# Sign products first in the last three visits, and a last cell with split gates, in a four-layer graph kernel

### What does this kernel compute?

```python
def gru_cell(x, h, w_ih, w_hh, b_ih, b_hh):
    gi = x @ w_ih.T + b_ih
    gh = h @ w_hh.T + b_hh
    ir, iz, inn = jnp.split(gi, 3, axis=1)
    hr, hz, hn = jnp.split(gh, 3, axis=1)
    r = jax.nn.sigmoid(ir + hr)
    z = jax.nn.sigmoid(iz + hz)
    n = jnp.tanh(inn + r * hn)
    return (1.0 - z) * n + z * h
...
node_support = jnp.concatenate([(A_node > 0).astype(h.dtype) @ h, (A_node < 0).astype(h.dtype) @ h], axis=1)
edge_output = gru_cell(node_support, h, w_ih_e, w_hh_e, b_ih_e, b_hh_e)
edge_support = gat(h, A_node, A_edge, W_gat, a_gat)
node_output = gru_cell(edge_support, h, w_ih_n, w_hh_n, b_ih_n, b_hh_n)
return d_edge[:, None] * edge_output + d_node[:, None] * node_output
```

### Which lines change?

Signs lead or alternate with products in the last three visits, and in the visit behind which a flag is read; the last but one cell stands one visit earlier, and its transposes cover all eight node tiles, so that the state is transposed there for the last cell too. In the last cell the scores stand between products, ScalarE takes the copy of the sums, and edge gates, state gates and node gates are three products, read and passed through tanh in two halves.

```diff
-CELL_AT = [5, 9, 13, 17, 21, 25, 29, 33]
+CELL_AT = [5, 9, 13, 17, 21, 25, 29]
+LAST_BUT_ONE = LAST_CELL - 1
...
+        EL = cnt_sb[:, :].rearrange("p (g c) -> p g c", g=G // 2)
...
+        def node_bank(g):
+            return (even[:, 0:HALF], odd[:, 0:HALF], mid[:, 0:HALF], mid[:, HALF:SB])[g - CELLS[LAST_CELL][1]]
...
             def cell_inputs(u):
                 p, g0, g1 = CELLS[u]
                 pe.wait_ge(eh_built, u + 1)
-                for g in range(g0, g1):
+                for g in range(g0, G if u == LAST_BUT_ONE else g1):
...
+            def state_gates(g, into):
+                nc.tensor.matmul(into[:, D:4 * D], ET[:, g, :], w_rest[:, 0:3 * D],
+                                 start=False, stop=True, skip_group_check=True).then_inc(edges_made, 1)
+            def node_gates(g, into):
+                nc.tensor.matmul(into[:, 0:4 * D], EL[:, g - CELLS[LAST_CELL][1], :], w_rest[:, 3 * D:7 * D],
+                                 start=True, stop=True, skip_group_check=True).then_inc(gates_made, 1)
...
                     vis = IN_SWEEP[5][done]
+                    if done >= len(IN_SWEEP[5]) - 3:
+                        break
...
+                    if vis.n == EXTRA_AFTER:
+                        sign_sums_may_begin(p, first)
+                        last_sign_product(vis, p, 0, first)
+                        last_product(vis, p, 0, first)
+                        last_sign_product(vis, p, 1, first)
+                        last_sign_product(vis, p, 2, first)
+                        last_product(vis, p, 1, first)
+                        last_sign_product(vis, p, 3, first)
+                        last_product(vis, p, 2, first)
+                        last_product(vis, p, 3, first)
+                    else:
+                        for q in range(Q):
+                            last_product(vis, p, q, first)
+                        for u, at in enumerate(CELL_AT):
+                            if done == at + 1:
+                                cell_gates(u)
+                        if p == LAST_CELL and first:
+                            cell_scores(LAST_BUT_ONE)
+                            turn_last_sums(LAST_BUT_ONE)
+                        sign_sums_may_begin(p, first)
+                        for q in range(Q):
+                            last_sign_product(vis, p, q, first)
...
+            before, but_one, end = IN_SWEEP[5][-3:]
+            for q in range(Q):
+                last_sign_product(before, LAST_CELL, q, False)
+                last_product(before, LAST_CELL, q, False)
+                if q == 2:
+                    cell_inputs(LAST_BUT_ONE)
+            cell_gates(LAST_BUT_ONE)
+            last_sign_product(but_one, LAST_CELL, 0, False)
+            last_sign_product(but_one, LAST_CELL, 1, False)
+            last_product(but_one, LAST_CELL, 0, False)
+            last_sign_product(but_one, LAST_CELL, 2, False)
+            last_product(but_one, LAST_CELL, 1, False)
+            last_sign_product(but_one, LAST_CELL, 3, False)
+            last_product(but_one, LAST_CELL, 2, False)
+            last_sign_product(end, LAST_CELL, 0, False)
+            last_sign_product(end, LAST_CELL, 1, False)
+            last_product(but_one, LAST_CELL, 3, False)
+            last_sign_product(end, LAST_CELL, 2, False)
+            last_sign_product(end, LAST_CELL, 3, False)
+            last_product(end, LAST_CELL, 0, False)
+            last_product(end, LAST_CELL, 1, False)
             cell_scores(LAST_CELL)
+            last_product(end, LAST_CELL, 2, False)
+            last_product(end, LAST_CELL, 3, False)
             pe.wait_ge(left_read, LAST_CELL)
-            pe.wait_ge(sp_made, len(SIGN_ROWS) - 1)
-            for g in range(CELLS[LAST_CELL][1], G):
+            pe.wait_ge(sp_made, len(SIGN_ROWS))
+            for g in mine[:2]:
                 edge_gates(LAST_CELL, g, gate_bank(LAST_CELL, g))
+            turn_last_sums(LAST_CELL)
+            for g in mine[2:]:
+                edge_gates(LAST_CELL, g, gate_bank(LAST_CELL, g))
+            for g in mine[:2]:
+                state_gates(g, gate_bank(LAST_CELL, g))
             cell_inputs(LAST_CELL)
+            for g in mine[2:]:
+                state_gates(g, gate_bank(LAST_CELL, g))
             pe.wait_ge(et_copied, len(CELLS))
-            for g in range(CELLS[LAST_CELL][1], G):
-                rest_gates(g, gate_bank(LAST_CELL, g))
+            for g in mine:
+                node_gates(g, node_bank(g))
...
+                        if (vis, q) == (IN_SWEEP[5][-3], 0):
+                            cell_exp(LAST_BUT_ONE)
+                        if (vis, q) == (IN_SWEEP[5][-3], 3):
+                            cell_turned(LAST_BUT_ONE)
+                        if (vis, q) == (IN_SWEEP[5][-2], 2):
+                            cell_resets(LAST_BUT_ONE)
+                        if (vis, q) == (IN_SWEEP[5][-2], 3):
+                            cell_tanh(LAST_BUT_ONE)
...
             copy_low(SIGN_NO[last_tile(VISITS[-1].n)], last_signs[LAST_CELL % 2])
+            cell_sqrt(LAST_BUT_ONE)
             cell_exp(LAST_CELL)
-            cell_turned(LAST_CELL)
-            cell_resets(LAST_CELL)
-            cell_tanh(LAST_CELL)
+            act.wait_ge(pe_used, PE_NO[last_tile(VISITS[-1].n)])
+            nc.scalar.copy(sums_home(p), left_sums[p % 2]).then_inc(last_left_kept, 1)
+            act.wait_ge(et_made, len(CELLS))
+            nc.scalar.copy(EL[:, :, :].rearrange("p g c -> p (g c)"), mid[:, g0 * P:g1 * P]).then_inc(et_copied, 1)
+            act.wait_ge(edges_read, g1 - g0)
+            nc.scalar.activation(gates[:, g0:g1, 0, D:3 * D], gates[:, g0:g1, 0, D:3 * D], ACT.Tanh, scale=0.5)\
+                .then_inc(edge_rz_made, 1)
+            act.wait_ge(gates_read, gates_before(len(CELLS)))
+            nc.scalar.activation(gates[:, g0:g1, 1, D:3 * D], gates[:, g0:g1, 1, D:3 * D], ACT.Tanh, scale=0.5)\
+                .then_inc(rz_made, 1)
...
-            softmax(LAST_CELL)
-            read_gates(LAST_CELL)
-            candidates(LAST_CELL)
+            read_gates(LAST_BUT_ONE)
+            candidates(LAST_BUT_ONE)
+            cells(LAST_BUT_ONE)
+            end_row(LAST_CELL)
+            finish(LAST_BUT_ONE)
+            shift_scores(LAST_CELL)
+            weights(LAST_CELL)
+            less_lower(LAST_CELL)
+            support(LAST_CELL)
+            mine, own = nodes(LAST_CELL)
+            for g in range(mine.start, mine.stop):
+                wait(edges_made, g - mine.start + 1)
+                tt(gates[:, g, 0, :], gate_bank(LAST_CELL, g)[:, 0:4 * D], bias[:, 0:4 * D], ALU.add).then_inc(edges_read, 1)
+            for g in range(mine.start, mine.stop):
+                wait(gates_made, gates_before(LAST_CELL) + g - mine.start + 1)
+                tt(gates[:, g, 1, :], node_bank(g)[:, 0:4 * D], bias[:, 4 * D:8 * D], ALU.add)\
+                    .then_inc(gates_read, 1)
...
+            wait(edge_cand_made, 1)
             cells(LAST_CELL)
             finish(LAST_CELL)
```

More of the change, by code:

```diff
@@ L431, in build @@
         gates_read = sem("gates_read")
+        last_left_kept = sem("last_left_kept")
+        edges_made = sem("edges_made")
+        edges_read = sem("edges_read")
+        edge_rz_made = sem("edge_rz_made")
+        edge_cand_ready = sem("edge_cand_ready")
+        edge_cand_made = sem("edge_cand_made")
         rz_made = sem("rz_made")
@@ L911, in cell_scores, with turn_last_sums @@
                 last.then_inc(e_made, 1)
-                pe.wait_ge(left_read, p + 1)
+            def turn_last_sums(u):
+                p, g0, g1 = CELLS[u]
+                if u < LAST_CELL:
+                    pe.wait_ge(left_read, p + 1)
+                else:
+                    pe.wait_ge(last_left_kept, 1)
                 for t in range(G // 2):
@@ L965, in last_sign_product, with sums_may_begin, sign_sums_may_begin @@
                     product_half_signs(src, vis.col * G + q * Q, last_signs[p % 2], first and q == 0).then_inc(signs_used, 1)
+            def sums_may_begin(p, c, first):
+                if first and p >= 2:
+                    pe.wait_ge(left_read, p - 1)
+                if first and p == 0:
+                    pe.wait_ge(pair_read, len(PAIR_ROWS) - 1)
+                    pe.wait_ge(pair_copied, len(PAIR_ROWS) - 1)
+                pe.wait_ge(x_made[3], made_no(3, c))
+            def sign_sums_may_begin(p, first):
+                if first and p == 0:
+                    pe.wait_ge(pair_read, len(PAIR_ROWS))
+                    pe.wait_ge(pair_copied, len(PAIR_ROWS))
+                if first and p >= 1:
+                    pe.wait_ge(lo_copied, SIGN_ROWS.index((5, p)) - 1)
+                    pe.wait_ge(sp_made, SIGN_ROWS.index((5, p)) - 1)
             done = 0
@@ L970, in _ @@
                     vis = IN_SWEEP[5][done]
+                    if done >= len(IN_SWEEP[5]) - 3:
+                        break
                     first = c == cols[0]
```

(81 more changed lines are left out.)

### Where does the old version spend its time?

One profiled execution on the slowest core, in us unless ns is written; L12 is line 12 of the kernel. 1 busy time (PEld: TensorE's weight loads), 2 busy tenths in 40 slices (PEclk: granted clock), 3 DMA queues, 4 the chain that ended last, 5 costly groups with the idle time before them and its releaser, 6 DMA issues.

```text
span 2546.6 us, 24562 instructions
## 1 busy us (share of the span) xinstructions
PE 2324.9 (91%) x8914; PEld 945.3 (37%) x8914; DVE 1084.2 (43%) x1285; ACT 1576.8 (62%) x1197; POOL 104.9 (4%) x189
## 2 busy tenths in 40 slices
PE   2456687899999999999999999999999999999997
PEld 0112222223344443344444434444444434444443
DVE  7899999899531102220111042211201134445444
ACT  7777777777665573967774603444444466566664
POOL 1000000000100000000000031000000020000000
PEclk9967888899999999999999999999999999999998
DMA  9999999999999899999998799766667587878883
GB/s 401 420 421 421 421 419 417 411 420 420 409 421 367 310 361 375 421 415 366 327 336 316 245 365 382 266 242 248 238 241 250 199 328 304 316 282 301 305 306 133
DMA packets 140688, 862.36 MB, mean 339 GB/s; under 512 B 22432, under 2 KB 22592, under 8 KB 40208
## 3 DMA queue, kind: packets, MB, share of 16 engines
q1 hardware_dynamic: 139792, 859.89, 87.0%
q0 software_dynamic: 768, 0.82, 0.1%
HBM read 858.55 MB, written 2.10 MB: 338 GB/s over the span
## 4 chain that ended last, share of the span: by engine, by line
PE 76%; DMA 13%; DVE 6%; ACT 4%; issue 1%; SPq 0%; DVEq 0%; ACTq 0%; POOL 0%; POOLq 0%
PE odd L684 21%; PE even L684 19%; DMA ring<-in_adj_t 13%; PE even L662 9%; PE tail L662 5%; PE mid L662 5%; DVE ring L1218 5%; PE tail L721 4%; PE even L671 2%; ACT signs L1032 2%; PE mid L928 2%; PE odd L721 2%; PE odd L702 1%; ACT signs L1043 1%; PE mid L714 1%
## 5 line engine op out<-in xcount | busy, mean ns | idle before, releaser
L1032 ACT ACTIVATE signs<-ring 128x2048 fp8e4<-128x2048 f32 x512 | 958.2, 1904 | 361.1 <-PE tail L721 165.1
L1218 DVE TENSOR_TENSOR ring<-ring 128x2048 f32<-128x2048 f32 (+3 forms) x317 | 616.8, 1946 | 57.6 <-DMA ring<-in_adj_t 30.8
L684 PE MATMUL odd<-ring,X 128*128 128x512 f32 x1216 | 526.4, 593 | 0.0
L1043 ACT ACTIVATE signs<-ring 128x2048 f16<-128x2048 f32 x256 | 488.7, 1909 | 19.5 <-issue 1.1
L684 PE MATMUL even<-ring,X 128*128 128x512 f32 x1152 | 498.8, 593 | 0.0
L662 PE MATMUL even<-ring,X 128*64 128x512 f32 x1472 | 352.1, 619 | 0.1
L684 PEld LDWEIGHTS odd<-ring,X 128*128 128x128 f32 x1216 | 230.3, 190 | 286.7 <-issue 284.7
L684 PEld LDWEIGHTS even<-ring,X 128*128 128x128 f32 x1152 | 218.0, 190 | 271.4 <-issue 269.9
L702 PE MATMUL odd<-signs,ones 128*32 128x512 fp8e4 x1024 | 121.8, 473 | 180.3 <-ACT signs L1032 180.2
L1218 DVE TENSOR_TENSOR ring<-odd,ring 64x512 f32<-64x512 f32 (+1 forms) x10 | 6.9, 687 | 500.7 <-PE odd L684 500.4
L662 PE MATMUL mid<-ring,X 128*64 128x512 f32 x896 | 215.9, 617 | 1.6 <-POOL ring L627 1.2
(11 more groups left out here) (176 smaller groups left out, 1214.7 us busy)
## 6 DMA issues: line engine op xcount, KB each, us to landing
ring<-in_adj_t SPq DMA_DIRECT2D x784, 1024.0 KB, 9.0
ring<-in_adj_t SPq DMA_DIRECT2D x64, 512.0 KB, 7.2
x_stage<-in_x SPq DMA_DIRECT2D x8, 256.0 KB, 12.2
out_y<-X SPq DMA_DIRECT2D x7, 256.0 KB, 7.5
out_y<-X SPq DMA_DIRECT2D x2, 128.0 KB, 2.0
x_stage<-in_bhhe POOLq DMA_DIRECT2D x1, 96.0 KB, 6.4
x_stage<-in_bhhn POOLq DMA_DIRECT2D x1, 96.0 KB, 8.0
ring<-in_bihe POOLq DMA_DIRECT2D x1, 64.0 KB, 5.9
```

The costliest lines, as they stand in the source:

```text
L684: last = nc.tensor.matmul(into[:, h * HALF:h * HALF + HALF], X[:, k_tile + kk, :], src[:, kk, h * HALF:h * HALF + HALF], start=first and k ...
L1032: nc.scalar.activation(signs[:, (SIGN_NO[t] - 1) % SIGN_SLOTS, :, :], ring[:, SLOT[t], :, :], ACT.Sign, saturate=False)\
L1043: nc.scalar.activation(scanned[:, n % 2, :, :], ring[:, SLOT[t], :, :], ACT.Relu, scale=-1.0, accum_out=neg_seen[:, n:n + 1]).then_inc(act ...
L1218: return do(*operands, **options)
```

### What were the times without the change?

| what | value |
|---|---|
| median of 3 runs | 2549.07 us (2547.81 to 2552.52) |
| profiled execution, its own time | 2548.33 us |
| profiled execution, its span | 2546.6 us |
| TensorE matmul busy | 2324.9 us, 91% |
| VectorE busy | 1084.2 us, 43% |
| ScalarE busy | 1576.8 us, 62% |
| HBM read over the span | 858.55 MB, 338 GB/s with the writes |
| chain that ended last | TensorE 76%, DMA 13%, VectorE 6%, ScalarE 4% |

### What did the forecast say?

TensorE bounds until the last product, then a chain through VectorE, ScalarE and TensorE. Minus 2.5 us and minus 4.6 us, together about 7 us, less 1 us given back for signs, gave 2543.0 us, range 2539.5 to 2547.5.

### What happened to the run time?

About level: a run takes 0.19% less time than it did.

The changed kernel took 2545.92 us (median of 22 runs, 2541.62 to 2548.51) against 2549.68 us (22 runs, 2547.81 to 2553.31): 3.8 us less by the medians, 0.15%. The ratio over all runs is 0.9981, 95% interval 0.9975 to 0.9987, a gain of 0.19%. The profiled execution took 2544.17 us; its span is 2542.4 us, 4.2 us under that of before.

The account below looks back on a forecast made before the run.

Parts of the forecast that it names:

- the 0.2% that had the smaller chance: Whole kernel: a time within 0.2% of before, chance 0.37, against 0.58 for faster by over 0.2%.
- the split of the last cell's gates: Last cell, gate inputs to end of the second cell's operations: 9.1 us against 13.7 before, minus 4.6 us.
- the gain from the leading signs: Last visits: scores ahead of two products, so gate inputs are built near 2522.6 instead of 2525.15, minus 2.5 us.
- signs that come late: Leading sign products: ScalarE's signs share their stretch with other work and a ring tile is freed later; 1 us given back.
- The work behind the last product: Last cell: only a copy of the sums, their turn and three VectorE operations remain, from 2519.3 to near 2522.6.
- the forecast's 0.8 us: Last visit: TensorE finishes its last product near 2519.3 instead of 2518.5, with four added transposes and scores ahead of products.
- The visit behind which a flag is read: Reordered early visit: counted as nothing in the forecast time.
- The feared other side: Three visits: TensorE waits for late tiles and signs by about 9 us in all, time 2551 us; slower by over 0.2%: 0.05.

### Why was the prediction right in direction and its gain too large?

The forecast was 2543.0 us, 6.1 us under the 2549.1 us then known; measured are 2545.92 against 2549.68 us, 3.8 us, inside the range that was given; the gain forecast is 1.6 times the one measured. The kernel is faster beyond its interval (ratio to before 0.9981, 0.9975 to 0.9987); by size it lies just inside the 0.2% that had the smaller chance.

**The main cause of the gain is the split of the last cell's gates.** Edge and state gates no longer wait for the softmax, the rest products shrink from 448 to 256 columns, and the two cells overlap. From the built support (the gate inputs) to the sum of both cells it takes 9.6 us where before took 13.7 us: 4.1 us. The forecast had 4.6 us for this step; it held. With the gates put back in one piece alone, the kernel took 2548.05 us against 2545.92, and this step 12.1 us: 2.5 us of the 4.1. The other 1.6 us are TensorE's clock, of which the forecast did not speak: before, the rest products ran largely at half clock (1.70 us for one of the node tiles), while with signs leading TensorE's products end closer to the rest products, and these still ran at full clock (0.92 us). Before, TensorE had idled 3.0 us ahead of the transposes and had a mean granted clock of 0.63 at 2528 to 2532 us, between half clock (1.2 GHz) and full clock (2.4 GHz); in the run with the gates in one piece and the signs leading it had idled 0.8 us and had 1.00. The Trainium skill, page "TensorE: Matmul & The Clock Gate", section "What's actually happening", says that the engine falls to 1.2 GHz when idle and returns to 2.4 GHz when busy; the traces agree. With the split, VectorE works through the step with no gap over 0.43 us, so the step goes by VectorE, and it took 9.6 us in all five profiled kernels that have the split, also in the one without the leading signs.

**The step that failed is the gain from the leading signs.** The forecast was that TensorE's last product would end only 0.8 us later than before and that the gate inputs would be built 2.5 us sooner, less 1 us for signs that come late. In the traces, counted from the start of the last row's first visit, the last product ends 4.0 us later (54.4 against 50.4 us) and the support is built 0.7 us later (57.7 against 57.0). The work behind the last product was forecast well: 3.3 us from there to the built support, and 3.3 us measured, where before took 6.6. What was wrong is when TensorE is done with its products. With the lead undone alone, the kernel took 2545.35 us against 2545.92, the same within the noise. The four microseconds are these:

- 0.98 us for the scores, which now stand between the products; the forecast's 0.8 us held these and the added transposes together.
- 0.9 us more of waiting (0.42 and 1.25 us for signs and some 0.14 us for the scores, against 0.17 and 0.76 us for signs before). The 1.25 us are for the very last tile. The forecast had 1 us for it, and its cause was the right one: the ring slot of the last tile is freed by a product that now ends 36.5 us behind the row's start and not 28.2 us, the DMA queues ran dry at 2500 to 2502 us (share 0.00), and the load landed at 2510.7 us.
- about 0.6 us for the transposes (1.03 against 0.44 us); forecast 0.4 us.
- the rest, about 1.5 us. A tile costs 2.84 us where value and sign products alternate and 2.65 us in groups, some 0.1 us a switch, and the changed order has some ten switches more, so about 1 us of the rest is estimated to be switching; where the last half microsecond goes isn't shown. The forecast had nothing for this.

That the order of products is where the gain went is shown: with the last visit but one reordered so that its first two products come ahead of its signs, the kernel took 2542.81 us (ratio to before 0.9971), the wait for the last sign was gone and the support was built at 55.9 us; with the visit before it in groups too, it took 2542.10 us (0.9966, 0.9954 to 0.9978) and the support was built at 54.2 us, 2.8 us sooner than before. The lead of the signs is worth what the forecast said once it doesn't delay the slot and alternates less.

**The visit behind which a flag is read was counted as nothing.** Its stretch is shorter: 28.8 to 28.9 us in the two profiled kernels with the old order, 26.1 to 27.7 us in the six with the new one. TensorE idles 2.3 to 2.7 us behind the flag instead of 3.6 to 3.8, and what follows at half clock is mostly shorter. A likely reason, which no run separates from others, is that the longer products now stand last (1.94 us for a tile's value product, 1.04 us for its sign product), so that more work is queued when the sequencer takes the branch. VectorE idles 6.4 to 6.8 us behind the same flag in every run. The Trainium skill, page "Runtime: NRT & Kernel Launch", section "Instruction fetch mechanics", says that a taken branch out of the fetched instructions stalls the engine for a fetch. The idle times agree with a dear branch; that fetching is the reason, no run here shows. In the whole time this part could not be measured: put into the kernel before alone it gave 0.9994 (0.9985 to 1.0003), and taken out of the changed kernel alone it left 0.9984 against 0.9981. What becomes of its 1 to 3 us stays open.

**The feared other side** (waits for tiles and signs of 9 us in all, 2551 us) was the right mechanism at a fifth of its size: some 1.8 us of waits, 0.9 us more than before.

### What carries over to other kernels?

When a consumer is moved ahead of another in a ring of buffers, ask which later load is waiting for the one that moved back: here one slot freed 8 us later cost a wait at the very end, and two products in front took it away. Keep two kinds of matmul in groups unless the alternation buys more than its switches cost (here about 0.1 us each). Work of the last, serial stage that doesn't depend on its last input (here the edge and state gates) is worth taking out first: it gave most of the measured gain.

### What did the runs show of the hardware?

Behind several cells' scores, TensorE fell to half clock in some executions and not in others, with the same program in this stretch: from 2100 to 2464 us the profiled kernels had one to three such spells at different cells, in which a visit's products took up to 9.2 instead of 7.1 us. The same stretch of unchanged program, from the first sign product behind the flag visit to the last row, took 369.3 us before and 370.4 us after. So a part worth 1 to 2 us is read from its own stretch, not from the whole.
